# A selective scan of 48 units a sample on one core: PSUM emptied in two copies, softplus in three passes, two of 24 weighings moved from GpSimd to VectorE

**Trace summary.** One profiled execution on the slowest core, in us unless ns is written; L12 is line 12 of the kernel. 1 busy time (PEld: TensorE's weight loads), 2 busy tenths in 40 slices (PEclk: granted clock), 3 DMA queues, 4 the chain that ended last, 5 costly groups with the idle time before them and its releaser, 6 DMA issues. The chain is left out here.

```text
span 6198.1 us, 55476 instructions
## 1 busy us (share of the span) xinstructions
PE 5056.9 (82%) x11296; PEld 2068.7 (33%) x11296; DVE 5283.2 (85%) x4735; ACT 3477.0 (56%) x4151; POOL 5563.1 (90%) x2410
## 2 busy tenths in 40 slices
PE   5888888888888888888888888888888888886558
PEld 2333333333333333333333333333333333332223
DVE  3899998888899998888999888889999888898373
ACT  3566555666665556666655566665555666655220
POOL 3999999999999999999999999999999999999000
PEclk7999999999999999999999999999999999999775
DMA  3554345434543454344434543454345434552106
GB/s 98 125 128 104 95 115 128 108 98 121 128 110 97 108 127 113 100 115 128 115 95 104 128 116 97 114 128 115 97 101 127 119 97 111 128 122 61 44 17 186
DMA packets 287097, 676.84 MB, mean 109 GB/s; under 512 B 126244, under 2 KB 126788, under 8 KB 284484
## 3 DMA queue, kind: packets, MB, share of 16 engines
q1 hardware_dynamic: 283204, 661.60, 42.8%
q10 hardware_dynamic: 3584, 12.58, 0.7%
HBM read 575.32 MB, written 48.23 MB: 101 GB/s over the span
## 5 line engine op out<-in xcount | busy, mean ns | idle before, releaser
L740 POOL TENSOR_TENSOR state<-du,bt 128x1024 f32<-128x1024 f32 x1536 | 3587.0, 2357 | 39.4 <-PE ypsum L488 38.8
L488 PE MATMUL ypsum<-state,ident 128*128 128x512 f32 x6144 | 2935.0, 616 | 405.8 <-POOL state L748 183.7
L697 ACT ACTIVATE decay<-delta,aneg 128x1024 f32<-128x1024 f32 x1536 | 1703.2, 1112 | 1539.9 <-DVE state L971 1065.2
L965 DVE TENSOR_TENSOR_SCAN state<-decay,state 128x1024 f32<-128x1024 f32 x768 | 1752.2, 2282 | 225.9 <-ACT decay L697 225.9
L965 DVE TENSOR_TENSOR_SCAN decay<-decay,state 128x1024 f32<-128x1024 f32 x768 | 1755.1, 2285 | 174.3 <-ACT decay L697 145.3
L748 POOL TENSOR_TENSOR state<-state,ct 128x1024 f32<-128x1024 f32 x768 | 1810.4, 2357 | 79.6 <-DVE state L965 79.6
L488 PEld LDWEIGHTS ypsum<-state,ident 128*128 128x128 f32 x6144 | 1176.9, 197 | 1929.0 <-issue 1519.1
L971 DVE TENSOR_TENSOR state<-decay,ct 128x1024 f32<-128x1024 f32 x768 | 937.1, 1220 | 62.1 <-DMA ct<-bc_d 7.7
L483 PE MATMUL ypsum<-yn,ident 128*128 128x512 f32 x384 | 295.0, 912 | 377.7 <-ACT yn L638 342.1
L377 PE MATMUL mp<-xpad,r 96*96 96x512 f32 x1152 | 530.9, 597 | 59.0 <-DVE x L930 47.7
L638 ACT ACTIVATE yn<-ypsum 32x1024 f32<-32x1024 f32 x384 | 388.8, 1013 | 26.1 <-PE ypsum L488 21.9
(11 more groups left out here) (180 smaller groups left out, 3586.5 us busy)
## 6 DMA issues: line engine op xcount, KB each, us to landing
bt<-bc_d SPq DMA_DIRECT2D x2048, 128.0 KB, 3.0
ct<-bc_d SPq DMA_DIRECT2D x2048, 128.0 KB, 3.8
du<-r SPq DMA_DIRECT2D x192, 128.0 KB, 3.3
bc_d<-r SPq DMA_DIRECT2D x64, 256.0 KB, 3.1
xin<-in_x SPq DMA_DIRECT2D x32, 384.0 KB, 4.0
du<-xrev SPq DMA_DIRECT2D x96, 128.0 KB, 2.9
du<-xwrap SPq DMA_DIRECT2D x96, 128.0 KB, 2.7
x3d<-x SPq DMA_DIRECT2D x32, 384.0 KB, 5.1
```

The lines of the kernel that those rows point to most:

```text
L488: last = nc.tensor.matmul(ypsum[:, HALF * h:HALF * (h + 1)], ident[:, :], state[u % STATE_RING][:, HALF * h:HALF * (h + 1)], start=(m == 0 ...
L697: nc.scalar.activation(decay[u % DECAY_RING][:, :], delta[:, j, :], ACT.Exp, scale=aneg[:, j, n:n + 1]).then_inc(exp_done, 1)
L740: nc.gpsimd.tensor_tensor(state[u % STATE_RING][:, :], du[:, j, :], bt[m][:, :], ALU.mult).then_inc(dbu_done, 1)
L965: V.tensor_tensor_scan(h if pool_weighs(u) else d, d, h, 0.0, ALU.mult, ALU.add).then_inc(scan_done, 1)
```

**Timings so far.**

- time, median of 3: 6204.07 us (6201.74 to 6206.52)
- the profiled execution's own time, and its span: 6200.06 us, 6198.1 us
- busy over the span: GpSimd 5563.1 us (90%), VectorE 5283.2 us (85%), TensorE 5056.9 us (82%), ScalarE 3477.0 us (56%)
- stretch 3000 to 5600 us: GpSimd 2551.30, VectorE 2333.80, TensorE 2179.35, ScalarE 1571.42 us busy; granted TensorE clock 0.94
- stretch 5750 to 6198.1 us, layer 3: 448.1 us, GpSimd 14.61 us busy
- VectorE scans, 2 groups of 768: 2282 and 2285 ns each
- VectorE weighing, 768: 1220 ns each
- ScalarE copies of 32x1024 from `ypsum`, 384: 1013 ns each, 388.8 us
- ScalarE copies of 128x1024 from `ypsum`, 96: 1024 ns each, 98.3 us
- TensorE matmul `ma<-yn,selj`, 384 instructions: 180.4 us busy

**Reference program.**

```python
x = x + _L0_conv_ref(_gn(x), ...)   # 3x3 convolution, its weights mixed of 8 experts for each sample
x = x + _L1_conv_ref(_gn(x), ...)   # the selective scan below
x = x + _L2_conv_ref(_gn(x), ...)   # largest neighbour difference, 1x1 convolution, norm, gelu
x = x + _L3_conv_ref(_gn(x), ...)   # spectral layer, in a second part of the kernel
...
xs = jnp.stack([xf, xt, xf[..., ::-1], xt[..., ::-1]], axis=1)     # 4 directions, xt is the transposed image
x_dbl = jnp.einsum('bkdl,kcd->bkcl', xs, x_proj_weight)
dts, Bs, Cs = jnp.split(x_dbl, [R, R + N], axis=2)                 # R = 6, N = 16 states
dts = jnp.einsum('bkrl,kdr->bkdl', dts, dt_projs_weight)
delta = jax.nn.softplus(dts + dt_projs_bias[None, :, :, None])
def step(h, inp):
    d, u, Bt, Ct = inp
    dA = jnp.exp(d[..., None] * A)
    h = dA * h + (d * u)[..., None] * Bt[:, :, None, :]
    y = jnp.einsum('bkdn,bkn->bkd', h, Ct)
    return (h, y)
...
ym = ys[:, 0:2] + ys[:, 2:4][..., ::-1]
y = ym[:, 0] + jnp.swapaxes(ym[:, 1].reshape(B, D, W, H), 2, 3).reshape(B, D, L)
```

**Patch.**

- Directions are laid out on the partitions in the order 0, 2, 1, 3. `evacuate` then needs two copies of 64 partitions in the last three of the six, not four of 32; it no longer turns the backward directions. TensorE reads `yn` backward for them instead: `cb0` and `cb1` have six matmuls each, not three.
- Softplus: the bias comes out of the `low_rank` matmul through a row of ones. ScalarE takes the absolute value of each half tile from its bank into `delta`, then Exp and Ln on the whole 1024 columns of `delta`. VectorE adds max(bank, 0) and `delta`, as before on each half.
- The row of the input of sample b+1 is loaded in slot 46 while sample b is being prepared, not at slot 0 of its own preparation.
- GpSimd weighs 22 of the 48 units: units 11 and 35 go to VectorE, which weighs 26.
- All other small steps get new slots in `AT`.

```diff
@@ -19,6 +19,8 @@
 NGROUP = C // CGROUP
 DIRS, STATES, RANK = 4, 16, 6
 DBLK = 32
+
+ORDER = (0, 2, 1, 3)
 NBLK = C // DBLK
 UNITS = STATES * NBLK
 PROJ = RANK + 2 * STATES
...
@@ -57,15 +59,15 @@
 
 
 
-SOFT = ("z", "ab", "ee", "el")
+SOFT = ("ab0", "ab1", "ee", "el")
 PRE_V = (gn(1) + ["po", "r1", "rr", "cv0", "cv1"] + gn(2) + ["s1", "b1"] + ["dl00", "dl01", "dl10", "dl11"])
 PRE_A = (["ln1", "ex1", "xp", "er", "wl", "w0", "w1", "ln2", "ex2", "xs0", "xs1", "xs2", "xf0", "xf1", "xs3",
-          "xt0", "xt1", "xd"] + [f"{s}{j}{h}" for j in range(2) for h in range(2) for s in SOFT])
+          "xt0", "xt1", "xd"] + [f"{s}{j}" for j in range(2) for s in SOFT])
 PRE_G = ["du0", "du1"]
 PRE_P = ["ga1", "gb1", "r", "w0", "w1", "cv0", "cv1", "ga2", "gb2", "xf0", "xf1", "xt0", "xt1",
          "dt00", "dt01", "dt10", "dt11"]
 LATE_V = ["dl20", "dl21"]
-LATE_A = [f"{s}2{h}" for h in range(2) for s in SOFT]
+LATE_A = [f"{s}2" for s in SOFT]
 LATE_G = ["du2"]
 LATE_P = ["dt20", "dt21"]
 POST_V = (["cb0", "cb1"] + gn(3) + [f"m{h}{n}" for h in range(2) for n in range(4)] + ["x30", "x31"] + gn(4))
...
@@ -74,22 +76,7 @@
 
 
 SLOTS = 2 * UNITS
-AT = {
-    "sync": {"in": 0, "x3": 46, "x1": 64, "u0": 70, "bc": 73, "u1": 75, "u2": 91},
-    "pe": {"dt20": 0, "ga1": 5, "dt21": 6, "gb1": 8, "cb0": 11, "r": 15, "cb1": 15, "ga3": 19, "w0": 21,
-           "gb3": 23, "w1": 26, "cv0": 32, "l0": 39, "l1": 40, "cv1": 45, "ga4": 47, "gb4": 50,
-           "ga2": 54, "gb2": 57, "c0": 57, "c1": 60, "xf0": 65, "xf1": 66, "xt0": 69, "xt1": 70,
-           "dt00": 73, "dt01": 74, "dt10": 81, "dt11": 82},
-    "act": {"z20": 2, "z21": 8, "rt1": 11, "xp": 14, "er": 17, "wl": 20, "w0": 25, "rt3": 26, "xw": 29,
-            "mz0": 30, "w1": 31, "mz1": 34, "ge": 42, "rt4": 53, "x4": 56, "c0": 59, "rt2": 60, "c1": 62,
-            "xs0": 63, "xs1": 64, "xs2": 65, "xf0": 67, "xf1": 68, "xs3": 69, "xt0": 71, "xt1": 72,
-            "xd": 73, "z00": 75, "z01": 77, "z10": 83, "z11": 85},
-    "pool": {"du2": 12, "du0": 82, "du1": 90},
-    "dve": {"st1": 3, "dl20": 5, "sp1": 7, "dl21": 10, "ve1": 10, "nm1": 13, "cb0": 14, "cb1": 17,
-            "st3": 17, "wl": 19, "sp3": 22, "ve3": 25, "nm3": 28, "m0": 32, "m1": 36, "cv0": 38, "x3": 44,
-            "st4": 45, "sp4": 49, "cv1": 52, "ve4": 52, "st2": 53, "nm4": 55, "sp2": 56, "ve2": 59,
-            "nm2": 62, "dl00": 78, "dl01": 80, "dl10": 86, "dl11": 88},
-}
+AT = {'sync': {'in': 46, 'x3': 56, 'x1': 50, 'u0': 64, 'bc': 72, 'u1': 78, 'u2': 82}, 'pe': {'dt20': 0, 'dt21': 1, 'ga1': 6, 'gb1': 8, 'cb0': 10, 'cb1': 12, 'r': 14, 'ga3': 18, 'w0': 19, 'gb3': 22, 'w1': 23, 'cv0': 33, 'l0': 40, 'l1': 43, 'cv1': 48, 'ga4': 49, 'gb4': 50, 'ga2': 54, 'gb2': 55, 'c0': 54, 'c1': 56, 'xf0': 61, 'xf1': 64, 'xt0': 67, 'xt1': 68, 'dt00': 71, 'dt01': 73, 'dt10': 80, 'dt11': 84}, 'act': {'z20': 0, 'z21': 2, 'sp20': 3, 'sp21': 4, 'rt1': 8, 'xp': 11, 'er': 16, 'wl': 19, 'w0': 24, 'rt3': 28, 'xw': 33, 'mz0': 35, 'w1': 28, 'mz1': 37, 'ge': 45, 'rt4': 51, 'x4': 54, 'c0': 55, 'rt2': 58, 'c1': 58, 'xs0': 60, 'xs1': 61, 'xs2': 63, 'xf0': 64, 'xf1': 65, 'xs3': 66, 'xt0': 69, 'xt1': 70, 'xd': 73, 'z00': 77, 'z01': 78, 'sp00': 80, 'sp01': 81, 'z10': 82, 'z11': 87, 'sp10': 88, 'sp11': 90}, 'pool': {'du2': 18, 'du0': 82, 'du1': 95}, 'dve': {'st1': 4, 'dl20': 6, 'dl21': 6, 'sp1': 8, 've1': 9, 'nm1': 10, 'cb0': 13, 'cb1': 17, 'st3': 18, 'wl': 18, 'sp3': 19, 've3': 28, 'nm3': 31, 'm0': 35, 'm1': 39, 'cv0': 42, 'x3': 46, 'st4': 47, 'sp4': 49, 'cv1': 54, 've4': 51, 'st2': 55, 'nm4': 52, 'sp2': 56, 've2': 58, 'nm2': 60, 'dl00': 78, 'dl01': 79, 'dl10': 90, 'dl11': 92}}
 MIX_PIECES, CONV_PIECES = 3, 5
 STATE_RING, DECAY_RING = 8, 2
 INPUT_LEAD, SUM_LAG = 3, 2
...
@@ -102,7 +89,7 @@
 
 
 def pool_weighs(u):
-    return u % 2 == 1
+    return u % 2 == 1 and u % 24 != 11
 
 
 POOL_UNITS = sum(pool_weighs(u) for u in range(UNITS))
...
@@ -265,8 +252,8 @@
                 if not first(b - 1, 0):
                     wait_inputs(sp, b - 1, HALF_UNITS + PASS * (j + 1) - 1)
                     sp.sem_inc(waits_passed)
-                for k in range(DIRS):
-                    sp.dma_start(du[DBLK * k:DBLK * (k + 1), j, :], xs[k][DBLK * j:DBLK * (j + 1), :]
+                for n, k in enumerate(ORDER):
+                    sp.dma_start(du[DBLK * n:DBLK * (n + 1), j, :], xs[k][DBLK * j:DBLK * (j + 1), :]
                                  ).then_inc(u_in[j], 16)
 
             def spread(sems, tiles, wait_user, b, p, half, m, row):
...
@@ -278,9 +265,9 @@
                     sp.sem_inc(waits_passed)
                 if m == 0 and half == 0:
                     passed(bc_out, b * 32 + 32)
-                for k in range(DIRS):
+                for n, k in enumerate(ORDER):
                     src = bc_d[p, row, k:k + 1, :].broadcast_to([DBLK, L])
-                    sp.dma_start(tiles[m][DBLK * k:DBLK * (k + 1), :], src).then_inc(sems[m], 16)
+                    sp.dma_start(tiles[m][DBLK * n:DBLK * (n + 1), :], src).then_inc(sems[m], 16)
 
             def spread_b(b, p, half, m):
                 spread(b_in, bt, wait_inputs, b, p, half, m, PASS * half + m)
...
@@ -290,8 +277,8 @@
 
             def pre(b, p, s):
                 if s == AT["sync"]["in"]:
-                    passed_step(prev, b - 1, "cv1")
-                    sp.dma_start(xin[:, :], x_of(b)).then_inc(x_in, 16)
+                    passed_step(prev, b, "cv1")
+                    sp.dma_start(xin[:, :], x_of(b + 1)).then_inc(x_in, 16)
                 if s == AT["sync"]["bc"]:
                     passed_step(prea, b, "xt1")
                     for f in range(2):
...
@@ -345,15 +332,15 @@
             def tail(b, p):
                 for s in range(SLOTS):
                     post(b, p, s)
+                passed(x_in, 16 * NB + 16)
                 passed(x3_out, 16 * NB)
                 passed(x1_out, 16 * NB)
 
+            sp.dma_start(xin[:, :], x_of(0)).then_inc(x_in, 16)
+            for dst, name in WEIGHTS:
+                sp.dma_start(dst[:], a[name]).then_inc(weights_in, 16)
             for s in range(SLOTS):
                 pre(0, 0, s)
-                if s == AT["sync"]["in"]:
-
-                    for dst, name in WEIGHTS:
-                        sp.dma_start(dst[:], a[name]).then_inc(weights_in, 16)
             for m in range(PASS):
                 spread_b(0, 0, 0, m)
             for m in range(PASS - 2):
...
@@ -440,7 +427,7 @@
             def late(b, p, s):
                 for h in range(2):
                     if s == AT["pe"][f"dt2{h}"]:
-                        low_rank("p", latep, latev, b, 2, h)
+                        low_rank("pa"[h], latep, latev, b, 2, h)
 
             def post(b, p, s):
                 at = AT["pe"]
...
@@ -448,8 +435,9 @@
                     if s == at[f"cb{h}"]:
 
                         wait(pe, y_out, b * 6 + 6)
-                        job("a", pop, b, f"cb{h}", [(ma[0:C, :], selj[:, j, :], yn[:, j, HALF * h:HALF * (h + 1)])
-                                                    for j in range(NBLK)], [(pov, f"cb{h}")])
+                        ways = [yn, yn[:, :, ::-1]]
+                        job("a", pop, b, f"cb{h}", [(ma[0:C, :], selj[:, r, j, :], ways[r][:, j, HALF * h:HALF * (h + 1)])
+                                                    for j in range(NBLK) for r in range(2)], [(pov, f"cb{h}")])
                 if s == at["ga3"]:
                     group_mean("a", pop, pov, b, 3)
                 if s == at["gb3"]:
...
@@ -545,19 +533,22 @@
             def hw(img):
                 return img.rearrange("p (h w) -> p h w", w=WW)
 
-            def softplus(steps, psteps, b, j, h, t):
-
+            def magnitude(steps, psteps, b, j, h):
 
                 wait_step(act, psteps, b, f"dt{j}{h}")
                 if not first(b - 1, 0):
                     act.wait_ge(exp_done, (b - 1) * UNITS + HALF_UNITS + PASS * (j + 1))
-                nc.scalar.activation(delta[:, j, HALF * h:HALF * (h + 1)], t[:, :], ACT.Identity,
-                                     bias=dtb[:, j:j + 1]).then_inc(steps.sem, 1)
-                nc.scalar.activation(t[:, :], t[:, :], ACT.Abs, bias=dtb[:, j:j + 1]).then_inc(steps.sem, 1)
-                wait_step(act, steps, b, f"ab{j}{h}")
-                nc.scalar.activation(t[:, :], t[:, :], ACT.Exp, scale=-1.0).then_inc(steps.sem, 1)
-                wait_step(act, steps, b, f"ee{j}{h}")
-                nc.scalar.activation(t[:, :], t[:, :], ACT.Ln, bias=1.0).then_inc(steps.sem, 1)
+                nc.scalar.activation(delta[:, j, HALF * h:HALF * (h + 1)], (mp, ma)[h][:, :],
+                                     ACT.Abs).then_inc(steps.sem, 1)
+
+            def softplus(steps, b, j, part):
+
+                if part == 0:
+                    wait_step(act, steps, b, f"ab1{j}")
+                    nc.scalar.activation(delta[:, j, :], delta[:, j, :], ACT.Exp, scale=-1.0).then_inc(steps.sem, 1)
+                else:
+                    wait_step(act, steps, b, f"ee{j}")
```

(61 more changed lines are left out.)

**Predicted.** GpSimd was taken as the bound, before and after: 176.5 us a sample falls to 171 us, 5.5 us x 32 = 176 us, so 6204 - 176 = 6028 us, 8 in 10 between 5990 and 6100 us.

**After the run.** Change in run time: -2.5%.

The changed kernel takes 6044.59 us (median of 4 runs, 6041.98 to 6051.99), the kernel before 6203.13 us in the same comparison: a ratio of 0.9745, 95% interval 0.9732 to 0.9757, 158.5 us less. The time lies inside the range given, 17 us above the predicted 6028 us.

A forecast was written before the change was run, and what follows sets the result against it.

The forecast's parts named there:

- GpSimd sets the pace.: GpSimd in the scan: 75 instructions of 2.307 us are 173.0 of 176.5 us a sample; two weighings fewer leave 168.4 us.
- The rest of the change only shrinks or grows its waits; with waits of 2.5 us, 171 us a sample.: Changes off GpSimd only alter its waits, to about 2.5 us; a sample takes 171 us, gaining 5.5 us.
- VectorE has 161 us of work under GpSimd's 168, TensorE 154.: Work per sample: VectorE rises from 158.4 to 160.9 us, TensorE from 147.9 to 153.5 us; GpSimd stays the bound.
- VectorE's waits for decays and for the input row should shrink.: VectorE in the scan: waits of 11.2 us a sample for decays and 2.2 us for the input row get shorter.
- Six microseconds less of copying.: ScalarE copies three times two tiles, not three times four: 6 us less, in blocks of 4 us that delay a decay.
- The way to the other side: VectorE without slack: its decay waits grow, hold GpSimd 9 us a sample; 177.5 us, about 6236 us; slower 0.05.

**Why the prediction was right in its number and wrong in its account.**

**The main cause.** The change gained 158.5 us, about two thirds of it because GpSimd, the engine with the most work, stopped waiting, and one third because it had less work. With its 24 weighings kept and everything else changed the kernel took 6094.8 us, 110 us less than before. GpSimd had idled 3.4 us a sample, and 16.9 us in the first one; now it idled 0.0 us between 2000 and 5000 us and started an instruction each 2.31 us. The two weighings moved to VectorE brought 50 us more, and only together with the rest: moved in the kernel before, alone, they cost 42 us (6247.0 us). The parts work together, as they show when they are added one after the other to the kernel before (6202 to 6207 us). Two copies for four: 6220.9 us. With the input row loaded a sample ahead: 6138.3 us. With the slots of the longer matmul jobs adjusted: 6112.1 us. With the new softplus and all new slots: 6094.8 us. With 22 weighings: 6044.6 us.

Short waits on GpSimd were not enough to make the two weighings pay. Moved in the kernel of 6112.1 us, where GpSimd waited only 0.7 us a sample, they gained nothing (6115.1 us), and its waits rose to 5.6 us. Something of what that kernel still lacked is needed: the new softplus, the remaining slots, the other bank of one matmul, or the other order in which ScalarE writes one of the directions. Which of them is open.

**"GpSimd sets the pace."** Right with 24 weighings: 75 instructions at 2.31 us are 173.3 us a sample, and 173.3 us were measured with no wait left. With 22 it is only the longest of several: 73 instructions are 168.4 us and the sample takes 171.8 us. With 20 the sample takes 175.8 us, as GpSimd waits 11.3 us a sample for VectorE's scans and for TensorE's sums.

**"The rest of the change only shrinks or grows its waits; with waits of 2.5 us, 171 us a sample."** This is the step that failed: the waits were taken as a small rest, nearly the same with and without the two weighings. They came out at 3.0 us, near the guess, but as the balance of two large effects, and that the total fits is luck to that extent. The other parts took 3.4 us away, all of them, and the two weighings brought 3.0 us back. The prediction gave the weighings 4.6 us a sample, 148 of its 176 us; they were worth 1.5 us a sample and 50 us.

**"VectorE has 161 us of work under GpSimd's 168, TensorE 154."** The busy sums were right (VectorE 160.8 us a sample, TensorE 153.1 us, from 2292.5 and 2183.5 of 2450 us times 171.8) and the conclusion from them was not. By the program, GpSimd writes into a ring of 8 state tiles and may run three units ahead, which couples the engines. Where TensorE stands for a copy out of PSUM, or VectorE for a row or a matmul, GpSimd stops a few microseconds later, however much room either has over the whole sample. Time freed on GpSimd inside such a stretch only brings it to the full ring earlier: at unit 35, which it no longer weighs, it saves 2.31 us and then waits 2.13 us. No run had another ring or another lead, so this coupling is read from the timelines and not tested.

**"VectorE's waits for decays and for the input row should shrink."** They did: 11.2 to 1.8 us a sample, and 2.2 to none. Not all of the first is relief: with GpSimd's 24 weighings kept and all else changed they were 5.4 us, and fell to 1.8 us only where VectorE had two weighings more. A new wait was missed: 3.2 us a sample for Exp and Ln, which now run on 1024 columns before VectorE may read the first half. It is as long with 24 weighings, where GpSimd never waits.

**"Six microseconds less of copying."** It was counted as relief for decays. It mattered as relief for TensorE as well, and by GpSimd's waits more so. With the copies alone cut into four again the changed kernel took 6216.0 us, 171 us more. GpSimd's waits for TensorE's sums rose from 1.6 to 6.0 us a sample, those for VectorE from 1.5 to 2.2 us; VectorE's waits for decays rose from 1.8 to 5.8 us. Part of what TensorE loses is its clock: after such a stop the granted clock was 0.50 (1.2 of 2.4 GHz), and the four matmuls that load `yn` back took 3.78 us where four of that size took 1.88 us at 1.00. Over the stretch the reload matmuls averaged 911 ns each before the change, 739 ns after it and 842 ns with the copies cut again. How much of the 171 us is the clock and how much the stop itself is open.

**Left out of the sum.** The first sample: 11.4 us, as VectorE no longer stood 13.4 us for the second sample's row. With 148 us in the samples, and 4 us lost behind GpSimd's last scan instruction, 155 of the 158 us are told.

**The way to the other side** that the prediction named was units weighed by VectorE in a row holding GpSimd, 9 us a sample and about 6236 us. The two weighings alone in the kernel before do that (9.4 us a sample, 6247.0 us), but not by its path: VectorE's waits for decays did not grow (10.3 us after 11.2), and over half of GpSimd's waits were for TensorE's sums. The other parts kept the change from it.

The Trainium skill's page "Perfetto Trace Analysis", section "Identifying Performance Opportunities", says to optimize the engine with the highest occupancy first, and, under "Optimization Strategy", to find the gaps on it and the semaphore that ends each. This case's runs agree: GpSimd was that engine (90% busy), and closing its gaps gained 110 us, while only taking work off it lost 42 us.

**What to carry to other kernels.**

Before work is moved off an engine that is nearly full, look at what ends its waits, and ask for each unit moved whether the ring behind it is free at that spot; a sum of busy times over the sample cannot tell. Closing the waits first is worth more here (110 us) than the move (50 us), but does not by itself make the move pay: try the move again after each step. A copy out of an accumulator bank stands in the way twice, once for the engine that copies and once for the one that wants to sum on; its length is worth more than its engine's idle time suggests. A part that lengthens a job elsewhere (six matmuls for three) has to be placed anew together with its reader, or it hides its own gain.

**What the runs showed of the hardware that was not expected.**

The same product of two 128x1024 float32 tiles took 2357 ns on GpSimd and 1220 ns on VectorE, 1.93 times as long, so moving one frees twice what it costs in busy time. The Trainium skill's page "GPSIMD Engine Reference", section "3.1 Elementwise — side-by-side cycle accounting", has 1.96 times for an addition of two float32 tensors of 2048 elements; the trace, with a multiplication of 1024, is near it.

A copy of 32 partitions by 1024 columns from PSUM took ScalarE 1013 ns, one of 64 partitions 1012 and 1018 ns, one of 128 partitions 1023 ns. The time does not go by the partitions, and four copies of 32 partitions cost four times one copy of 128.

GpSimd's mean duration read 2387 ns in the stretch where it never waited and 2353 to 2360 ns where it did, while back to back an instruction started each 2.31 us in both. Starts, not durations, give its capacity.

Behind one stop of TensorE of 2.75 us its granted clock was 0.50, and four 128x512 matmuls took 3.78 us and not 1.88 us. It is not so behind every stop of that length: with 20 weighings on GpSimd the same four matmuls took 1.98 us behind a stop of 2.76 us. The engine that waits for these sums pays for the stop and for the slow matmuls behind it.
